# A convolution and wavelet kernel on one core: low-part weights applied to two stacked image rows per matmul, expert kernels streamed from HBM, channel sums and bias moved off their own matmuls

## The chip, the cores and the metric

The kernel runs on one core of a Trainium2 chip. The metric is the time of one execution on the device in microseconds (us), the median over several runs.

## The reference

For each of 16 images (64 channels, 112 x 112), group normalisation over pairs of channels is followed by a 3 x 3 convolution whose weights are a mix of four expert kernels; the mix comes from a small attention on the pooled channels. A second group normalisation is followed by a dual-tree wavelet transform, a complex two-layer mixing of channel blocks, and the inverse transform. Both layers have a residual:

```python
x = x + _L0_conv_ref(_gn(x), conv_w, att_w1, att_w2)   # out = einsum(conv with 4 experts, softmax weights)
x = x + _L1_conv_ref(_gn(x), w1, w2, b1, b2)           # _dtcwt_fwd -> relu mix -> mix + b2 -> _dtcwt_inv
```

## The kernel before

All wide products run on TensorE (PE) in fp16, with each fp32 operand split into a high and a low fp16 part. One image after the other goes through the same stages; a loop over the 16 images (`Fori(0, B)`) is written on every engine, and semaphores tie the engines together.

**Convolution.** `xs` holds the normalised image with a one-pixel border: partitions 0 to 63 the high part of 64 channels, 64 to 127 the low part. `conv_bank(kk, slot)` (line 332) makes 8 output rows in one PSUM bank: the 128 x 128 stationary operand is a piece of `xs` (image positions by high and low channels), the moving operand a piece of `w16`, the weights. For each of 10 input rows and 3 column offsets there are two matmuls on the same piece of `xs`, one with the high part of the weights and one with their low part: 60 matmuls of 64, 128 or 192 columns, 9216 columns in all. There are 14 banks to an image. Bank 0 is computed at the end of the image before (`first_bank`), banks 1 to 3 are written out one after the other, and banks 4 to 13 run in a hardware loop of five iterations with two banks each (`pairs(pe, 4, NCONV, conv)`, line 601). In that loop the address of the stationary operand depends on the loop counter, so an instruction of PE's queue computes it into a register first: the profile names it FUSED_REGOPS (the order of the program: ISA), an *address step* below. ScalarE (ACT) casts each bank to fp16 and squares it, VectorE (DVE) makes the low part `x1` and measures the next image's chunk (`bn_stats`), GpSimd (POOL) adds up the squares.

**Sums.** `channel_sums(kk)` (line 327) adds the output of a bank over rows and columns with two 512-column matmuls of ones; eight fp32 matmuls (line 611) sum the squares after the last bank. DVE then picks the group sums (`gn1_steps`, line 851).

**Column steps and mixing** follow, with row steps (`row_step`, line 363) in another hardware loop, partly with an address step for each matmul.

**Inverse.** For each of 8 groups `e` of 4 channels, in two units `p` of 32 channels, PE runs `rows_low`, `rows_high`, `cols_bands` (line 475) and `cols_residual` (line 455). The last opens an output bank with a 448-column matmul for the bias (64 x 112 stationary `b2U`, line 461) and adds `x1` with 8 matmuls of 112 columns (line 465).

**Queues.** SyncE (SP) issues every DMA in program order: in `store_and_split` (line 264), after each `e` the output is stored (line 270), after odd `e` a chunk of the next image is stacked into `xs` by four DMAs (`stack_chunk`, line 257) and another chunk is loaded (`load_chunk`, line 238). All four expert kernels lie in `k_cw`; DVE mixes them in `kernel_steps` (line 837), two operations after each `e` of unit 1.

Of the kernel before, what the change touches and what calls it, by code (L numbers as in the profile page):

```python
# [40 lines left out]
def _constants():  # L41
# [35 lines left out]
    c["icol"] = np.concatenate([g0h, g0l, g1h, (S5 * S5 * np.eye(H)).astype(np.float16)], 1)  # L77
# [12 lines left out]
    uc, v = np.zeros((64, H), np.float32), np.zeros((64, EG, W), np.float16)  # L90
    for part in range(4):
        for cc in range(EG):
            for q in range(4):
                r = 16 * part + 4 * cc + q
                uc[r] = S5 * 2 * s * u[q]
                v[r, cc] = split(S5 * t[q])[part % 2]
    c["b2u"], c["b2v"] = uc, v.reshape(64, EG * W)
# [15 lines left out]
    pg = (np.arange(UNITS)[None] * PC + (np.arange(128) % C // 2)[:, None]) // 2  # L113
    c["pick"] = (pg[:, :, None] == np.arange(C // 2)).astype(np.float32).reshape(128, UNITS * C // 2)
# [10 lines left out]
def dynconv_dtcwt_kernel(nc, A, out):  # L125
# [8 lines left out]
    with ctx:  # L134
        def sb(name, shape, dt):
            return ctx.enter_context(nc.sbuf_tensor(name, shape, dt))

        loads = ("colf", "rowf", "lowf", "icol", "ilh", "ihh", "b2u", "b2v", "m1s", "m2s", "selg", "selc", "diag",
                 "pick", "gsel", "half", "b1", "b2", "aw1", "aw2", "cw")
# [6 lines left out]
        b2U = sb("b2U", [64, C // EG, H], fp16)  # L146
        ones16 = sb("ones16", [128, 128], fp16)
# [6 lines left out]
        x1w = sb("x1", [W, 2 * C * H + SPILL], fp16)  # L154
        x1 = x1w[:, 0:2 * C * H].rearrange("p (a c h) -> p a c h", a=2, c=C)
# [18 lines left out]
        Iw = sb("I", [W, 2, 4 * EG * H + SPILL], fp16)  # L174
        I = Iw[:, :, 0:4 * EG * H].rearrange("p s (a c l h) -> p s a c l h", a=2, c=EG, l=2)
        O = sb("O", [H, 2, EG, W], fp32)
        wc = sb("wc", [128, TAPS], fp32)
        w16 = sb("w16", [128, 2, TAPS], fp16)
# [4 lines left out]
        junk = sb("junk", [128, C // 2], fp32)  # L183
# [14 lines left out]
        names = """weights_in stats_in consts_in bst_done pads setup_chain bias_image bias_hi bias_rest bias_lo chunk_norm chunk_hi chunk_lo  # L198
            a_chain groups pow0 att1 logits expd
            conv_done x1_lo sq_done acc_done x1_last sums_done sumsq_done m0_diag g_chain pow1 scale_row  # L200
# [4 lines left out]
        xs_in = [ctx.enter_context(nc.semaphore(f"xs_in{s}")) for s in range(2)]  # L205
        x0_in = [ctx.enter_context(nc.semaphore(f"x0_in{q}")) for q in range(NCH)]
# [9 lines left out]
        A_MOMENTS, A_VARIANCE, A_POOLED, A_HIDDEN, A_LOGITS, A_LINKS = 2, 6, 8, 9, 12, 21  # L216
        G_POW, G_SCALES, G_BIAS, G_ROWS, G_LINKS, N_SETUP = 9, 13, 15, 17, 19, 6
# [20 lines left out]
        def _(sp):  # L238
# [17 lines left out]
            def stack_chunk(nn, q):  # L256

                sp.wait_ge(S["chunk_lo"], nn * NCH + q + 1)
                for part in range(2):
                    for f in range(2):  # L260
                        r0 = 1 + f * HALF + q * CH
                        sp.dma_start(xs[64 * part:64 * part + 64, r0:r0 + CH, :],
                                     xring[64 * f:64 * f + 64, q % 2, part, :, :]).then_inc(xs_in[q % 2], 16)

            def store_and_split(n, u, p, after, nn):

                for e in range(NE):
# [22 lines left out]
            for name in late_loads:  # L290
                sp.dma_start(k[name][:], A[name]).then_inc(S["consts_in"], 16)
            sp.wait_ge(S["pads"], 1)
            for q in range(NCH):
                stack_chunk(0, q)
            with sp.Fori(0, B) as b:
# [4 lines left out]
            for s in range(2):  # L300
                sp.wait_ge(xs_in[s], (B + 1) * 64 * XS_CHUNKS[s])
# [4 lines left out]
        def _(pe):  # L306
# [3 lines left out]
            def x1_channel(part, ch):  # L310
                return x1w[:, bass.ds((part * C + ch) * H, LW)]
# [15 lines left out]
            def channel_sums(kk, first=False, last=False):  # L327

                for part in range(2):
                    i = mm(PS[:, 0, :], ones16[0:W, :], x1[:, part, :, bass.ds(kk * ROWS, ROWS)],  # L330
                       start=first and part == 0, stop=last and part == 1, skip_group_check=True)
                return i

            def conv_bank(kk, slot):

                n, last = 0, 6 * (ROWS + 2) - 1
                for row in range(ROWS + 2):
                    lo, hi = max(row - 2, 0), min(row, ROWS - 1)
                    for dx in range(3):
                        w0 = (dx * 3 + lo - (row - 2)) * C  # L340
                        for part in range(2):
                            i = mm(PS[:, 6 + slot, lo * C:(hi + 1) * C], xsw[:, bass.ds((kk * ROWS + row) * WP + dx, LW)],  # L342
                                   w16[:, part, w0:w0 + (hi - lo + 1) * C], start=(n == 0), stop=(n == last),
                                   skip_group_check=True)
                            n += 1
# [110 lines left out]
            def cols_residual(u, p, e):  # L456

                if e >= 2:
                    pe.wait_ge(S["o_ready"], u * NE + e - 1)
                bank = F_BANKS[e % 2]  # L460
                mm(PS[0:H, bank, 0:EG * W], b2U[:, p * NE + e, :], k["b2v"][:], start=True, stop=False,  # L461
                   skip_group_check=True)
                for c in range(EG):
                    for dpart in range(2):
                        mm(PS[:, bank, 112 * c:112 * c + 112], x1_channel(dpart, p * PC + e * EG + c),  # L465
                           k["icol"][:, 336:448], start=False, stop=False, skip_group_check=True)
# [95 lines left out]
            def chunk_in(n, q):  # L562

                pe.wait_ge(xs_in[q % 2], n * (64 * XS_CHUNKS[q % 2]) + 64 * (q // 2 + 1))
# [13 lines left out]
            pe.wait_ge(S["bias_lo"], 1)  # L578
# [681 lines left out]
```

## Time and profile before

| | |
|---|---|
| median of 3 runs | 4186.54 us (4185.98 to 4192.03) |
| profiled execution | 4185.21 us, span 4183.4 us |
| PE busy | 3882.7 us, 93% of the span |
| DVE, ACT, POOL busy | 61%, 50%, 36% |
| granted TensorE clock, mean | 0.993 |
| DMA queue of the program | 196640 packets, 215.51 MB, 20.0% of 16 engines |

The span is the time from the first to the last instruction. A matmul's row shows its own duration with the time in the pipeline; the distance between two starts tells how fast matmuls follow each other. In timeline rows the columns are start, time covered, engine, line, operation, tiles, shape, count, and in brackets how long the engine stood idle before it and who ended that.

### The profile page before, as it was taken

How to read it: one execution, taken by the hardware profiler on the slowest of the kernel's cores; microseconds unless marked ns; L12 is line 12 of the kernel's file. 1: busy time of each engine (PE TensorE's matmuls, PEld its weight loads, DVE VectorE, ACT ScalarE, POOL GpSimd, SP SyncE). 2: the span in 40 equal slices, each digit the busy share in tenths (PEclk: the TensorE clock that was granted, in tenths of full speed). 3: DMA queues.
4: the chain of work that ended last, by engine and by line, in shares of the span. 5: the costliest groups of instructions: out<-in, count | busy, mean ns of one | idle time of the engine just before them, and what ended most of it. 6: DMA issues, size and time to landing. Idle time of an engine off the chain costs nothing.

```text
span 4183.4 us, 161820 instructions
## 1 busy us (share of the span) xinstructions
PE 3882.7 (93%) x63236; PEld 3349.4 (80%) x63236; DVE 2537.9 (61%) x4308; ACT 2074.5 (50%) x3740; POOL 1506.6 (36%) x1193
## 2 busy tenths in 40 slices
PE   5999999999999999999999999999999999999999
PEld 5778887787877788787887878878788787887877
DVE  4765747656476564755747567475674746747476
ACT  2654626546264562645536455363553635536355
POOL 3433424344243432424325243252432424334243
PEclk9999999999999999999999999999999999999999
DMA  4121221212212022220222202222021220212202
GB/s 117 31 75 32 52 70 33 70 30 53 74 39 62 27 53 75 52 53 23 56 71 53 57 19 67 60 53 57 19 75 53 52 62 21 76 45 52 66 25 71
DMA packets 197166, 222.82 MB, mean 53 GB/s; under 512 B 135184, under 2 KB 166816, under 8 KB 196512
## 3 DMA queue, kind: packets, MB, share of 16 engines
q1 hardware_dynamic: 196640, 215.51, 20.0%
q8 instruction: 366, 6.00, 0.6%
q14 instruction: 160, 1.31, 0.1%
HBM read 108.49 MB, written 51.38 MB: 38 GB/s over the span
## 4 chain that ended last, share of the span: by engine, by line
issue 46%; POOL 25%; PE 24%; DVE 2%; POOLq 1%; ACT 1%; SPq 0%; DMA 0%; DVEq 0%
POOL R L1143 11%; POOL Y L1135 6%; PE PS L452 5%; PE PS L475 4%; POOL TL L1162 4%; PE PS L342 4%; POOL RP L1153 3%; PE PS L438 2%; PE PS L465 2%; PE PS L447 2%; PE PS L461 1%; ACT rt L666 1%; DVE R L775 1%; PE PS L416 1%; PE PS L360 1%
## 5 line engine op out<-in xcount | busy, mean ns | idle before, releaser
L342 PEld LDWEIGHTS PS<-w,xs 128*128 (+1 forms) x13500 | 953.0, 99 | 150.3 <-issue 110.8
L342 PE MATMUL PS<-w,xs 128*128 128x192 f16 (+2 forms) x13500 | 980.3, 233 | 82.3 <-issue 72.8
L1143 POOL TENSOR_TENSOR R<-rt,R 128x672 f16<-128x672 f32 x416 | 607.5, 1460 | 712.8 <-DVE R L939 712.8
L641 ACT CAST x<-PS 112x512 f32 (+1 forms) x224 | 131.3, 586 | 897.4 <-PE PS L342 897.4
L775 DVE TENSOR_TENSOR Y<-PS,Y 128x256 f32 (+3 forms) x896 | 457.1, 552 | 194.3 <-ACT Y L674 193.1
L775 DVE TENSOR_TENSOR x<-PS,x 112x512 f32 (+1 forms) x224 | 154.9, 692 | 688.2 <-ACT Y L647 641.6
L666 ACT ACTIVATE rt<-PS,b1s 128x448 f32<-128x448 f32 (+1 forms) x896 | 435.9, 537 | 199.9 <-POOL R L1143 145.6
L1147 POOL TENSOR_TENSOR xring<-xc,xring 128x896 f16<-128x896 f32 x112 | 205.0, 1830 | 847.7 <-ACT xring L697 847.7
L1135 POOL TENSOR_TENSOR Y<-Y 112x512 f32<-112x512 f32 x208 | 264.4, 1271 | 647.8 <-ACT Y L647 647.8
L395 PE MATMUL PS<-Z,m1w 64*128 64x336 f16 x5376 | 465.4, 303 | 22.8 <-ACT rt L666 17.8
L932 DVE SCALAR_TENSOR_TENSOR Z<-PS,scol,Z 128x672 f16<-128x672 f32 x448 | 408.4, 915 | 115.0 <-ACT Z L658 109.5
L688 ACT CAST I<-PS 112x896 f16<-112x896 f32 x256 | 232.0, 906 | 433.6 <-PE PS L452 433.6
L775 DVE TENSOR_TENSOR I<-PS,I 112x896 f16<-112x896 f32 x256 | 279.0, 1090 | 252.5 <-ACT I L688 252.5
L452 PE MATMUL PS<-k_ihh,Y 128*128 128x112 f16 x6144 | 418.0, 213 | 0.0
L379 PE MATMUL PS<-k_rowf,T 112*128 112x224 f16 x1792 | 417.3, 262 | 0.3
L409 PEld LDWEIGHTS PS<-m2w,R 128*64 128x64 f16 x10752 | 221.0, 112 | 239.8 <-issue 158.7
L658 ACT ACTIVATE Z<-PS,scol 128x672 f16<-128x672 f32 x448 | 368.2, 823 | 87.5 <-PE PS L379 82.1
L376 PE MATMUL PS<-k_rowf,T 112*128 112x112 f16 x1792 | 367.8, 215 | 28.5 <-DVE Z L932 14.5
L416 PE MATMUL PS<-m2w,R 128*128 128x128 f16 x5376 | 377.9, 220 | 0.0
L409 PE MATMUL PS<-m2w,R 128*64 128x64 f16 x10752 | 276.3, 198 | 107.3 <-POOL R L1143 41.9
L395 PEld LDWEIGHTS PS<-Z,m1w 64*128 64x128 f16 x5376 | 257.8, 94 | 142.0 <-issue 51.1
L651 ACT CAST T<-PS 112x448 f16<-112x448 f32 x512 | 261.4, 533 | 216.7 <-PE PS L360 215.3
(125 smaller groups left out, 7168.4 us busy)
## 6 DMA issues: line engine op xcount, KB each, us to landing
xc<-in_x SPq DMA_DIRECT2D x448, 224.0 KB, 3.5
xs<-xring SPq DMA_DIRECT2D x476, 114.0 KB, 2.4
out<-O SPq DMA_DIRECT2D x256, 196.0 KB, 2.5
Y<-in_x SPq DMA_DIRECT2D x14, 224.0 KB, 5.8
k_cw<-in_cw SPq DMA_DIRECT2D x1, 1152.0 KB, 5.2
xc<-in_m1raw SPq DMA_DIRECT2D x1, 256.0 KB, 2.7
rt<-in_m2raw SPq DMA_DIRECT2D x1, 128.0 KB, 2.6
k_m1s<-in_m1s SPq DMA_DIRECT2D x1, 128.0 KB, 2.6
```

Of the source, the lines that this page charges most:

```text
L342: i = mm(PS[:, 6 + slot, lo * C:(hi + 1) * C], xsw[:, bass.ds((kk * ROWS + row) * WP + dx, LW)], w16[:, part, w0:w0 + (hi - lo + 1) * C], ...
L379: i = mm(o[:, 112:336], high, f[:, 0:224], start=False, stop=(part == 1), skip_group_check=True)
L395: i = mm(PS[:, 2 + jj, 0:JG * RW], m1w[r, p, hp, wpart, :], mv, start=(n == 0), stop=(n == 5))
L409: mm(o1[64 * hp:64 * hp + 64], R[:, slot, dpart, jj, 0:64], m2w[:, p, wpart, 64 * hp:64 * hp + 64], start=(jj == 0 and dpart + wpart == 0) ...
L416: i = mm(o2, R[:, slot, dpart, jj, 64:192], m2w[:, p, wpart, :], start=(jj == 0 and dpart + wpart == 0), stop=(jj == 2 * JG - 1 and dpart ...
L452: i = mm(hi, Y2w[:, bass.ds(((dpart * 2 + hp) * PC + ch) * W, LW)], k["ihh"][:, f * 224 + hp * 112:f * 224 + hp * 112 + 112], start=False, ...
L658: nc.scalar.activation(Z[:, slot, 0, :, :], PS[:, banks:banks + JG, 0:ZW], ACT.Copy, scale=scol[:, p:p + 1]).then_inc(S["z_hi"], 1)
L666: ins = nc.scalar.activation(rt[:, :, :, :].rearrange("p (j q) b i -> p q j (b i)", j=JG)[:, :, :, c0:c1], PS[:, 2:4, 0:JG * RW].rearrange ...
L775: return v.tensor_tensor(o, a, b_, op)
L932: v.scalar_tensor_tensor(Z[:, slot, 1, :, :], PS[:, banks:banks + JG, 0:ZW], scol[:, p:p + 1], Z[:, slot, 0, :, :], ALU.mult, ALU.subtract ...
L1135: v.tensor_tensor(acc, acc, sq[:, slot, :], ALU.add).then_inc(S["acc_done"], 1)
L1143: v.tensor_tensor(bands(slot, 1), rt[:, :, :, :], bands(slot, 0), ALU.subtract).then_inc(S["r_lo"], 1)
```

## The change

1. The products of the low-part weights with x's low part are dropped, and those with x's high part are made two image rows at a time. A new tile `xp` holds the high part of an even row on partitions 0 to 63 and of the next odd row on 64 to 127; the moving operand is `wpair`, four row taps wide. A bank has 30 matmuls on `xs` as before and 15 on `xp` (128 or 256 columns): 45 matmuls, 7680 columns.
2. `xp` is filled by four more DMAs for each chunk.
3. The experts' kernels are streamed: two slots `cw`, a DMA for each expert, issued on SP behind the stores of unit 1 (`next_expert`).
4. `channel_sums` goes. DVE reduces each bank over its rows, POOL adds that up, and nine fp32 matmuls of one column follow the last bank; the next bank of a PSUM slot now waits for DVE's reduction (`x1_sum`) where it waited for `x1_lo`.
5. The bias lies on partitions 112 to 127 of `x1`, put there once by 16 small DMAs, and its pattern under the identity in `irest`: the 448-column matmul goes.

```diff
-            def channel_sums(kk, first=False, last=False):
-                for part in range(2):
-                    i = mm(PS[:, 0, :], ones16[0:W, :], x1[:, part, :, bass.ds(kk * ROWS, ROWS)], ...
             def conv_bank(kk, slot):
                 for row in range(ROWS + 2):
                     lo, hi = max(row - 2, 0), min(row, ROWS - 1)
                     for dx in range(3):
                         w0 = (dx * 3 + lo - (row - 2)) * C
-                        for part in range(2):
-                            i = mm(PS[:, 6 + slot, lo * C:(hi + 1) * C], xsw[:, bass.ds((kk * ROWS + row) * WP + dx, LW)],
-                                   w16[:, part, w0:w0 + (hi - lo + 1) * C], start=(n == 0), stop=(n == last),
+                        mm(PS[:, 6 + slot, lo * C:(hi + 1) * C], xsw[:, bass.ds((kk * ROWS + row) * WP + dx, LW)],
+                           w16[:, w0:w0 + (hi - lo + 1) * C], start=(row == 0 and dx == 0), stop=False, ...
+                for m in range(ROWS // 2 + 1):
+                    lo, hi = max(2 * m - 2, 0), min(2 * m + 1, ROWS - 1)
+                    t0 = lo - (2 * m - 2)
+                    for dx in range(3):
+                        i = mm(PS[:, 6 + slot, lo * C:(hi + 1) * C], xpw[:, bass.ds((kk * (ROWS // 2) + m) * WP + dx, LW)],
+                               wpair[:, dx, t0:t0 + hi - lo + 1, :], start=False, stop=(m == ROWS // 2 and dx == 2), ...
...
                 def conv(kk, o, t):
+                    pe.wait_ge(S["x1_sum"], b * NCONV + kk - 1)
                     conv_bank(kk, o)
-                    pe.wait_ge(S["x1_lo"], b * NCONV + kk)
-                    channel_sums(kk - 2)
...
             def cols_residual(u, p, e):
-                mm(PS[0:H, bank, 0:EG * W], b2U[:, p * NE + e, :], k["b2v"][:], start=True, stop=False, ...
                 for c in range(EG):
-                    for dpart in range(2):
-                        mm(PS[:, bank, 112 * c:112 * c + 112], x1_channel(dpart, p * PC + e * EG + c), k["icol"][:, 336:448], ...
+                    ch = p * PC + e * EG + c
+                    mm(PS[:, bank, 112 * c:112 * c + 112], x1w[:, bass.ds(ch * H, LW)], k["irest"][:], start=(c == 0), ...
+                    mm(PS[:, bank, 112 * c:112 * c + 112], x1_channel(1, ch), k["irest"][0:W, :], start=False, ...
...
             def stack_chunk(nn, q):
+                for odd in range(2):
+                    for f in range(2):
+                        m0 = (f * HALF + q * CH) // 2 + 1 - odd
+                        sp.dma_start(xp[64 * odd:64 * odd + 64, m0:m0 + CH // 2, :],
+                                     xring[64 * f:64 * f + 64, q % 2, 0, 1 - odd:CH:2, :]).then_inc(xs_in[q % 2], 16)
+            def next_expert(nn, e):
+                sp.wait_ge(S["a_chain"], nn * A_LINKS + A_EXPERTS + e)
+                load_expert((e + 2) % NEXP)
...
             def store_and_split(n, u, p, after, nn):
+                    if p == 1 and e < NEXP:
+                        next_expert(nn, e)
...
+            for e in range(NEXP):
+                next_expert(0, e)
+            sp.wait_ge(S["bias_lo"], 1)
+            for part in range(4):
+                for c in range(EG):
+                    sp.dma_start(rows[H + 4 * part:H + 4 * part + 4, :, c, :], bias_parts[...]).then_inc(S["bias_rows"], 16)
...
+                if last:
+                    dve.wait_ge(S["sq_done"], (b + 1) * NCONV)
+                v.tensor_reduce(bank_sum[:, slot, :], PS[0:W, 6 + slot, :].rearrange("p (r c) -> p c r", r=ROWS), AX.X, ALU.add)\
+                    .then_inc(S["x1_sum"], 1)
```

`kernel_steps` on DVE now takes one expert after each of `e` = 0 to 3 of unit 1, then the high parts at 4 and the two halves of `wpair` at 5. Its wait for an expert (`cw_in`) is new.

On PE, at the head of the hardware loop over banks 4 to 13, the program before has (ISA and REGISTER_ALU are address steps or loop bookkeeping, L342 the convolution):

```order
L232 ISA
L342 REGISTER_ALU
L342 MATMUL PS<-w16,xs 128x64 x2
L342 ISA
L342 MATMUL PS<-w16,xs 128x64 x2
L342 ISA
L342 MATMUL PS<-w16,xs 128x64 x2
```

and the changed one, at the same place (L366 are the matmuls on `xs`):

```order
L239 ISA
L366 ISA [waits x1_sum]
L366 MATMUL PS<-w16,xs 128x64
L366 ISA
L366 MATMUL PS<-w16,xs 128x64
L366 ISA
L366 MATMUL PS<-w16,xs 128x64
```

Where one address step served two matmuls, each matmul now has its own; the bank goes on in the same way through the matmuls on `xp` (L372), so a bank in the loop has 45 address steps where it had 30 (and two more for the sums).

On SP, around the stacking of chunk 4 after `e` = 1 of unit 1, the program before has:

```order
L268 REGISTER_ALU
L269 ISA [waits o_ready]
L269 DMA out<-O 112x4x112
L258 REGISTER_ALU
L262 DMA xs<-xring 64x912 [waits chunk_lo]
L262 DMA xs<-xring 64x912 x3
L243 DMA xc<-in_x 64x896 x2
```

and the changed one:

```order
L288 REGISTER_ALU
L289 ISA [waits o_ready]
L289 DMA out<-O 112x4x112
L265 REGISTER_ALU
L269 DMA xs<-xring 64x912 [waits chunk_lo]
L269 DMA xs<-xring 64x912 x3
L274 DMA xp<-xring 64x4x114 x4
L250 DMA xc<-in_x 64x896 x2
L282 REGISTER_ALU
L278 DMA cw<-in_cw 128x576 [waits a_chain]
```

The load of an expert (here expert 3) stands last, behind eight stacking DMAs and two chunk loads.

## Rows read from the trace of the kernel before

**Rows 1.** The page, busy time, share and instructions of each engine.

```profile
PE 3882.7 (93%) x63236; PEld 3349.4 (80%) x63236; DVE 2537.9 (61%) x4308; ACT 2074.5 (50%) x3740; POOL 1506.6 (36%) x1193
```

**Rows 2.** Timeline of PE, convolution of one image.

```profile
2377.96 8.29 PE L342 MATMUL PS<-w,xs 128*128 128x192 f16 x96 [2.95 <-issue]
...
2386.52 4.15 PE L342 MATMUL PS<-w,xs 128*128 128x64 f16 x60
2390.51 0.60 PE L330 MATMUL PS<-x,ones 112*128 112x512 f16 x2
2390.95 4.15 PE L342 MATMUL PS<-w,xs 128*128 128x64 f16 x60
...
2399.83 4.50 PE L342 MATMUL PS<-w,xs 128*128 128x64 f16 x60
...
2436.27 1.03 PE L330 MATMUL PS<-x,ones 112*128 x4
```

**Rows 3.** Stretches of equal length, L342 alone: span, busy (count) of PE and PEld, clock.

```profile
2399.79:2400.32 0.53, 0.49 (x8) 0.47 (x8) 1.00 0.00 0
2373.33:2373.86 0.53, 0.52 (x13) 0.53 (x14) 1.00 0.06 17
```

**Rows 4.** Line 342, the instructions of PE's queue: count, minimum, median, maximum ns.

```profile
L342 PEldq FUSED_REGOPS  x4720: 46/46/79, 66.4 to 3985.5; - x197
```

**Rows 5.** Timeline of PE, row step in the hardware loop, one address step per matmul.

```profile
2219.99 0.27 PE L379 MATMUL PS<-k_rowf,T 112*128 112x224 f16 x1
2220.11 0.22 PE L376 MATMUL PS<-k_rowf,T 112*128 112x112 f16 x1
2220.24 0.27 PE L379 MATMUL PS<-k_rowf,T 112*128 112x224 f16 x1
```

**Rows 6.** The same row step's matmuls outside the loop, no address steps.

```profile
126.76 0.21 PE L376 MATMUL PS<-k_rowf,T 112*128 112x112 f16 x1
126.81 0.26 PE L379 MATMUL PS<-k_rowf,T 112*128 112x224 f16 x1
```

**Rows 7.** Timeline of DVE behind the last bank of an image.

```profile
2438.48 0.69 DVE L861 TENSOR_REDUCE gst<-PS 128x32 f32<-128x512 f32 x1 [0.17 <-PE PS L330]
2439.21 0.68 DVE L857 SCALAR_TENSOR_TENSOR junk<-gst,k_pick 128x32 f32<-128x32 f32 x1
...
2446.27 4.34 DVE L775 TENSOR_TENSOR T<-PS,T 112x448 f16<-112x448 f32 x8
```

**Rows 8.** Timeline of PE, inverse of unit 1.

```profile
2359.80 1.15 PE L475 MATMUL PS<-k_icol,I 112*128 112x112 f16 x20
2360.88 0.39 PE L461 MATMUL PS<-k_b2v,b2U 64*112 64x448 f16 x1
2361.20 0.57 PE L465 MATMUL PS<-k_icol,x 112*128 112x112 f16 x8
...
2363.77 1.15 PE L475 MATMUL PS<-k_icol,I 112*128 112x112 f16 x20
```

**Rows 9.** Timelines of SP's queue and of DVE, inverse of unit 1.

```profile
2347.39 3.15 SPq L262 DMA_DIRECT2D xs<-xring  x4
2355.32 2.43 SPq L262 DMA_DIRECT2D xs<-xring  x4
2350.56 2.64 DVE L843 SCALAR_TENSOR_TENSOR wc<-k_cw,sm,wc 128x576 f32<-128x576 f32 x2
```

**Rows 10.** The page, DMA issues: KB each, median us from issue to landing.

```profile
xc<-in_x SPq DMA_DIRECT2D x448, 224.0 KB, 3.5
xs<-xring SPq DMA_DIRECT2D x476, 114.0 KB, 2.4
```

**Rows 11.** Timelines of SP's queue and of PE, the start of the program.

```profile
30.45 24.94 SPq L262 DMA_DIRECT2D xs<-xring  x28
44.66 14.88 PE L342 MATMUL PS<-w,xs 128*128 128x64 f16 x180 [9.50 <-DVE w L775]
```

**Rows 12.** A stretch at an image's start: span, busy by engine, clock, DMA.

```profile
2378.40:2381.60 3.20, 3.20 (x23) 3.04 (x22) 0.63 (x1) 0.00 (x0) 0.00 (x0) 0.50 0.03 8
```

More of the change, by code:

```diff
@@ L89, in _constants @@
     t = [(G0 + G1).T @ e, (G0 + G1).T @ o, G1.T @ e, G1.T @ o]
-    uc, v = np.zeros((64, H), np.float32), np.zeros((64, EG, W), np.float16)
+    uc, rest = np.zeros((64, H), np.float32), np.zeros((128, W), np.float16)
+    rest[0:H] = S5 * S5 * np.eye(H)
     for part in range(4):
[L92 to L97, printed above, removed]
+        for q in range(4):
+            for cc in range(EG):
+                uc[16 * part + 4 * cc + q] = S5 * 2 * s * u[q]
+            rest[H + 4 * part + q] = split(S5 * t[q])[part % 2]
+    c["b2u"], c["irest"] = uc, rest
     m1 = np.zeros((2, 2, 2, 2))
@@ L205, in dynconv_dtcwt_kernel @@
         xs_in = [ctx.enter_context(nc.semaphore(f"xs_in{s}")) for s in range(2)]
+        cw_in = [ctx.enter_context(nc.semaphore(f"cw_in{s}")) for s in range(2)]
         x0_in = [ctx.enter_context(nc.semaphore(f"x0_in{q}")) for q in range(NCH)]
@@ L291, in _ @@
                 sp.dma_start(k[name][:], A[name]).then_inc(S["consts_in"], 16)
+            for e in range(2):
+                load_expert(e)
             sp.wait_ge(S["pads"], 1)
@@ L601, in _ @@
                 pairs(pe, 4, NCONV, conv)
-                channel_sums(NCONV - 2)
                 pe.wait_ge(S["m0_diag"], b + 1)
@@ L605, in _ @@
                 pe.wait_ge(S["x1_lo"], (b + 1) * NCONV)
[L606 removed]
+                pe.wait_ge(S["x1_sum"], (b + 1) * NCONV - 1)
                 for s in range(4):
                     column_step(u0, 0, s, S1_BANKS[s], 0)
+                column_step(u0, 0, 4, S1_BANKS[0], 4)
                 pe.wait_ge(S["acc_done"], (b + 1) * NCONV)
+                mm(PS[0:C, 1, 0:1], acc_sum[:], ones32[:, 0:1], start=True, stop=True, skip_group_check=True)
                 for r in range(ROWS):
[L611 to L613 removed]
+                    i = mm(PS[0:C, 1, 1:2], acc[:, r * C:(r + 1) * C], ones32[:, 0:1], start=(r == 0), stop=(r == ROWS - 1),
+                           skip_group_check=True)
+                i.then_inc(S["sums_done"], 1)
+                for s in range(5, 8):
+                    column_step(u0, 0, s, S1_BANKS[s % 4], 4)
+                pe.wait_ge(S["g_chain"], b * G_LINKS + G_SUMS)
+                for p in range(UNITS):
+                    i = mm(PS[:, 1, 8 + 2 * p:10 + 2 * p], k["pick"][:, p * 128:(p + 1) * 128], csum[:], start=True, stop=True,
+                           skip_group_check=True)
+                i.then_inc(S["group_sums"], 1)
+                for s in range(8, NS1):
                     column_step(u0, 0, s, S1_BANKS[s % 4], 4)
@@ L848, in kernel_steps, with expert @@
-                for op in ops:
-                    link(op)
-                    yield
+                taps = wc[:].rearrange("p (d n) -> p d n", d=3)
+                high = w16[:].rearrange("p (d n) -> p d n", d=3)
+                pair = wpair[:, :, :, :].rearrange("p d t c -> p d (t c)")
+                def expert(e):
+                    dve.wait_ge(cw_in[e % 2], (nn * 2 + (e // 2 + 1)) * 16)
+                    if e == 0:
+                        link(lambda: v.tensor_scalar(wc[:], cw[:, 0, :], AW[:, 0:1], None, ALU.mult))
+                    else:
+                        link(lambda: v.scalar_tensor_tensor(wc[:], cw[:, e % 2, :], AW[:, e:e + 1], wc[:], ALU.mult, ALU.add))
@@ new lines, in kernel_steps @@
+                link(lambda: v.reciprocal(RSUM, SUM))
+                link(lambda: v.tensor_scalar(AW, EXPD, RSUM, None, ALU.mult))
+                for e in range(NEXP):
+                    expert(e)
+                    yield
+                link(lambda: v.scalar_tensor_tensor(mid, k["diag"][:], SD, mid, ALU.mult, ALU.add))
+                link(lambda: v.tensor_copy(w16[:], wc[:]))
+                yield
+                link(lambda: tt(pair[0:C, :, 0:3 * C], taps[0:C], high[0:C], ALU.subtract))
@@ L1114, in small1 @@
                             steps[0] = kernel_steps(nn, link)
-                        for _ in range(2):
-                            next(steps[0], None)
+                        next(steps[0], None)
                 inverse(u1, 1, nn, small1)
```

129 lines of the change are left out of this document (63 added, 66 removed).

## The prediction

> **What bounds the kernel now.** The page's first part comes first: PE is busy for 93% of the span [rows 1], so a matmul taken away should count in full unless something else sets PE's pace where it stood. The timeline of PE over one image's convolution shows that pace. A bank written out takes 2390.51 − 2386.52 = 3.99 us, the two sum matmuls behind it 2390.95 − 2390.51 = 0.44 us [rows 2]. The hardware loop over banks 4 to 13 runs from 2390.95 to about 2436.7 (the last row's first two matmuls belong to it): 45.75 us, 9.15 us for an iteration of two banks with their sums. The bank that follows a turn of the loop covers 4.50 us where the first one covers 4.15 [rows 2]; the reader is to ask why the same 60 matmuls take 0.35 us longer.
>
> The answer is in two views that the page doesn't lead to. In equal stretches of 0.53 us at the same clock, the head of a bank behind a turn of the loop starts 8 matmuls, that of a bank written out 13 [rows 3]. Both are 64-column and 128-column matmuls with the same operands, and the only difference is the address steps: line 342 has 4720 of them [rows 4], 295 for each image, that is 30 for each of ten banks but for a few that other instructions carry. Eight matmuls are four address steps, so one costs PE's queue about 0.53 / 4 = 0.13 us, with two matmuls in its shadow. The address step's own 46 ns [rows 4] is only a part of that. With one matmul to an address step it is no cheaper: in the row step inside its loop the starts are 0.12 and 0.13 us apart [rows 5], while outside the loop the same 112-column matmul is followed by the next after 0.05 us [rows 6]. So I read 0.12 to 0.14 us for an address step, whatever hangs on it. Before, that is hidden: 30 x 0.13 = 3.9 us against 3.99 us of matmuls.
>
> **The change, part by part** (for one image; 16 images).
>
> *The loop over banks 4 to 13.* A bank keeps 7680 of 9216 columns, 3.99 x 7680 / 9216 = 3.33 us of matmuls. But it has 45 address steps, 45 x 0.13 = 5.85 us: the queue, not the array, now sets the pace. Price bounds: 0.12 us (rows 5's shorter distance), 0.14 (rows 3's stretch with its edges); I take 0.13, the middle, which both views give. The turn of the loop, before 0.35 us beyond the hidden part, is now fully bare, and the wait for `x1_sum` is an instruction more: 0.6 us for an iteration, an estimate between 0.35 and 0.9. An iteration is 2 x 5.85 + 0.6 = 12.3 us against 9.15; five of them are **+15.75 us**. The new wait at a bank's head costs nothing: it asks for the bank before last, and DVE's added reduction (0.69 us, the same size as L861 [rows 7]) and POOL's small addition have a whole bank of 5.9 us as cover. The fetch gap at an image's start (2.95 us [rows 2]) stays.
>
> *Four banks written out* (0 to 3) have no address steps and gain what the columns say: 4 x (3.99 − 3.33) = **−2.65**. Two sums behind banks 2 and 3: 2 x 0.44 = **−0.9** [rows 2]. The sums inside the loop are already in its 9.15 us.
>
> *Behind the last bank* DVE sets the pace: it reduces, picks and evicts column steps without a break up to the eight in 4.34 us [rows 7]. Gone are the 0.69 us reduction, four picks (0.68 us the first, with its wait; some 0.25 the others) and a 0.2 us reduction, about 2.3; new are the wait for ACT's last square (about 0.7), the bank reduction (0.69) and two small copies (0.3). **−0.6**; should the new sums on PE come later than the fifth column step, nothing is left of it.
>
> *The bias matmul.* The bands' 20 matmuls take 20 x 0.05 from 2359.80, to about 2360.79; the residual begins at 2361.20 [rows 8]. So the bias costs 0.41 us, more than its 0.32 between starts, since its loading doesn't overlap. PE is not waiting there, so 15 of 16 count (the first one of unit 1 stands in a wait): **−6.2**. A group of this unit then takes 3.97 − 0.41 = 3.55 us [rows 8].
>
> *Streaming the experts.* Loads and the 64-row subtractions lie beside other work but for one. Expert 3's load stands on SP behind a store (0.4 us and loop bookkeeping, some 0.75 together), eight stacking DMAs and two chunk loads. Four stacking DMAs took 3.15 us at that place, and 2.43 without a wait, 0.61 each [rows 9]. Counted from the second output: 0.75 + 3.15 + 4 x 0.61 + 2 x 0.6 + 0.6 = 8.1 us to the issue's end, and 3.5 us to land (the price of a chunk load [rows 10]): 11.6. DVE wants it after 2 x 3.55 = 7.1 plus an output of 0.6. So DVE stands 4 us, and behind it wait the expert itself (2.64 / 2 = 1.3 us [rows 9]), a normalisation and the sixth group's low part. PE has some 2.5 us more until it needs that low part, which leaves **+1.5** (bounds 0 and 3). Waits in SP's program order thus hold DVE, and DVE holds PE.
>
> *Sum:* 15.75 − 2.65 − 0.9 − 0.6 − 6.2 + 1.5 = +6.9 for an image, **+110 us** for 16.
>
> *Start of the program,* once. Stacking 28 DMAs took from 30.45 to 55.4 [rows 11]; 56 at 0.61 to 0.64, with SP the bound, end at about 66. Now PE's first bank waits for more: experts 2 and 3 are loaded only then (3.5 us and two mixing steps of 1.3), and behind them 16 bias DMAs (10 us, 2.4 to land [rows 10]). First bank at 66 + 7 + 1.2 + 10 + 2.4 = 87 us against 44.66. On the other side, the first three banks took 14.88 us instead of 12.0 and another wait followed [rows 11], some 5 us that the late start spares. **+37**, bounds 20 and 50.
>
> Together +147 us. The profiled execution took 4185.2 us (1.3 below the median of the runs), so **4332 us**.
>
> **A rule that speaks the other way.** By the Trainium skill, "TensorE: Matmul & The Clock Gate", section "Wait — 56ns, not 53.3ns?", a warm matmul follows the last after N / 2.4 GHz plus about 2.5 ns, and never sooner than 25 ns. By that every bank would fall to its columns' time, in the loop too, and the kernel would be near 3900 us (the first rival below). The banks written out follow it; rows 3 and 5 say that matmuls with an address step of their own don't.
>
> **The rivals.**
>
> *The address steps are hidden (faster).* If a step with one matmul cost less than that matmul, the loop would gain too: 14 x 0.66 = 9.3, 12 x 0.44 = 5.3, and 0.6 and 6.2 as above, less 1.5: −19.9 for an image, −318, with the start **3904 us**. For it speaks PE's share [rows 1]; against it rows 3 and 5. It decides below a step of 0.08 us. Chance 0.08.
>
> *The step is cheaper than read, and all cancels (no change).* The loop has 450 steps for an image and 3.0 us of turns; the other terms give 2.65 + 0.9 + 0.6 + 6.2 − 1.5 = 8.85 us back, and the start takes 37 / 16 = 2.3 us of that. The total stands still where 450 p + 3.0 = 45.75 + 8.85 − 2.3, at p = 0.11 us. Rows 5's distances begin at 0.12, with PE behind a queue that was just drained. Chance 0.03 within 0.2% of 4186.5, about what a measurement can tell from no change, and 0.03 for a little faster, near **4150**.
>
> *The clock falls (slower still).* In the loop PE's array would work 3.33 of 5.95 us. Behind the idle 2.95 us of an image's start the granted clock is 0.50 [rows 12], the 1.2 GHz level. If it fell in the loop, a bank would take 2 x 3.33 = 6.7 us instead of 5.95, at most 0.75 x 160 = 120 us more: **4450 us** if throughout. No row shows a loop of this kind. Chance 0.08.
>
> *DVE stands longer for experts.* Each further us is 16 us; it is in the range.
>
> **How the numbers follow.** The forecast has 0.78. The step's bounds (0.12 and 0.14) are −72 and +72 us, 450 x 0.01 x 16; the experts ±24, the start ±15, bias and turn together ±25. These rarely add up in full: 4255 to 4405, which also takes in most of a clock that falls for a part of the loop. Left outside are the two faster rivals and the worst of the clock, 0.2. Slower by over 0.2%: 0.78 + 0.08; I give 0.86. No change 0.03, faster 0.11.
>
> **What would show it.** In the changed profile: the loop over banks 4 to 13 lasts about 61 us, with matmuls of 64 to 192 columns all about 0.13 us apart; a bank written out takes 3.3 us; PE's busy share falls in the convolution; DVE waits some 4 us for a DMA of `cw` in unit 1, and PE 1 to 2 us behind it; the residual follows the bands at once; the first bank starts near 87 us. The forecast is wrong if the loop's matmuls start closer than 0.11 us, if the clock stands at 0.50 through it, or if DVE finds its experts in time.

## The result

The change makes the kernel slower: 4429.07 us (median of 4 runs, 4426.03 to 4431.55) against 4187.27 us before (4185.98 to 4192.03). The ratio is 1.0575, its 95% interval 1.0557 to 1.0593. The profiled execution has a span of 4424.2 us, 240.8 more than before (4183.4). The forecast was 4332 us, 4255 to 4405: the sign and the main cause are right, the time lies 24 us above the range.

The page of the profile after, in the line that answers to [rows 1], and the shares of the chain of work that ended last, before and after:

```profile
PE 3974.1 (90%) x59253; PEld 3294.0 (74%) x59253; DVE 2656.7 (60%) x4421; ACT 2074.4 (47%) x3740; POOL 1583.4 (36%) x1420
issue 46%; POOL 25%; PE 24%; DVE 2%; POOLq 1%; ACT 1%; SPq 0%; DMA 0%; DVEq 0%
PE 36%; issue 30%; POOL 18%; SPq 6%; DVE 4%; DMA 3%; ACT 2%; POOLq 1%; DVEq 0%; ACTq 0%
```

PE has 3983 matmuls fewer and is busy for 91.4 us more. "issue" is time in which an engine waited for nothing that the profile shows. It falls from 46% to 30% although every matmul of the loop now has an address step, so this share is no measure of the steps; the timelines below are.

**Where the time went.** The table gives the mean of images 2 to 15, each stage being the distance between the starts of two first matmuls: the one on `m0d` behind the last bank, mix1 of unit 0, the high rows of unit 0, mix1 of unit 1, the high rows of unit 1, the next image's first bank, and `m0d` again.

| stage, us for an image | before | after | forecast of the difference | difference |
|---|---|---|---|---|
| convolution | 70.79 | 82.02 | | +11.23 |
| columns | 14.85 | 15.61 | +11.6 with the convolution | +0.76 |
| mixing, both units | 105.11 | 105.19 | 0 | +0.08 |
| inverse of unit 0 | 38.65 | 36.78 | −3.3 (eight biases) | −1.87 |
| inverse of unit 1 | 28.80 | 31.09 | −1.4 (seven biases, experts +1.5) | +2.29 |
| sum | 258.20 | 270.68 | +6.9 | +12.5 |

Sixteen times 12.5 is 200 us. The first bank starts at 85.89 us (87 forecast, 44.66 before [rows 11]) and brings the rest. The convolution and the columns together came out 0.4 us above the forecast, but in part because errors cancel (see below); what is missing in the sum is in the two inverses, 5.1 us for an image.

The timeline of PE after, convolution of one image (columns as in [rows 2]).

```profile
2528.62 3.33 PE L366 MATMUL PS<-w,xs 128*128 128x64 f16 x30 [3.33 <-DMA xp<-xring]
...
2533.59 2.16 PE L366 MATMUL PS<-w,xs 128*128 128x64 f16 x30
2535.58 1.48 PE L372 MATMUL PS<-wpair,xp 128*128 128x128 f16 x15
2536.90 2.16 PE L366 MATMUL PS<-w,xs 128*128 128x64 f16 x30
...
2558.97 4.00 PE L366 MATMUL PS<-w,xs 128*128 128x64 f16 x30
2562.91 2.08 PE L372 MATMUL PS<-wpair,xp 128*128 128x128 f16 x15
2565.45 4.06 PE L366 MATMUL PS<-w,xs 128*128 128x64 f16 x30 [0.46 <-issue]
2569.45 2.08 PE L372 MATMUL PS<-wpair,xp 128*128 128x128 f16 x15
2571.59 4.03 PE L366 MATMUL PS<-w,xs 128*128 128x64 f16 x30
...
2603.03 0.43 PE L628 MATMUL PS<-m0d,ones 64*128 64x64 f32 x2 [0.15 <-issue]
```

The same 45 matmuls take 2536.90 − 2533.59 = 3.31 us written out and 2571.59 − 2565.45 = 6.14 us in the loop. The loop starts at 2540.21 and ends at 2603.03: 62.8 us, where it was 45.75.

At an image's start PE stands once, at bank 1, for 3.33 us. Before, it stood twice: at bank 1 and again 24 matmuls later, which is the gap of 2.95 us of [rows 2]. The waits of PE (us in total, times, longest) have two for each of 15 images before, and one in run 11 below:

```profile
2373.34 1.67 PE L342 MATMUL PS<-w,xs 128*128 128x64 f16 x24 [2.62 <-issue]
PE PS L342 <- issue: 72.8, 30, 3.2
PE PS L373 <- issue: 42.3, 15, 3.2
```

In the changed kernel the view puts most of these gaps down to a DMA of `xp` that ended in them. Run 6, which stacks no `xp` there, has them too, as "issue". Gaps of over 1 us add up to 4.9 us for an image before and 3.1 after. What makes them, and why one is gone, was not tested.

The timelines after in unit 1's inverse of one image: PE at the bands (L504) and around them, with the windows view of two stretches behind the wait (span, busy and count of PE, PEld, DVE, ACT and POOL, granted clock, DMA share, GB/s).

```profile
2500.76 1.15 PE L504 MATMUL PS<-k_icol,I 112*128 112x112 f16 x20
...
2504.32 1.15 PE L504 MATMUL PS<-k_icol,I 112*128 112x112 f16 x20
2505.30 0.21 PE L492 MATMUL PS<-k_irest,x 128*128 128x112 f16 x1
...
2514.26 1.14 PE L504 MATMUL PS<-k_icol,I 112*128 112x112 f16 x20 [2.65 <-DVE I L809]
...
2515.65 1.22 PE L467 MATMUL PS<-RP,TL 112*128 112x112 f16 x12
...
2519.43 1.15 PE L504 MATMUL PS<-k_icol,I 112*128 112x112 f16 x20
```

```profile
2515.75:2519.16 3.41, 3.41 (x41) 3.41 (x38) 3.38 (x5) 0.00 (x0) 0.77 (x1) 0.50 0.67 148
2519.20:2522.00 2.80, 2.80 (x54) 2.80 (x52) 2.05 (x3) 0.91 (x1) 0.00 (x0) 1.00 0.95 249
```

A group takes 2504.32 − 2500.76 = 3.56 us where it took 3.97 [rows 8], as forecast. But PE then stands 2.65 us for DVE, and 1.5 us behind this wait the granted clock falls to 0.50, the 1.2 GHz level, for 3.4 us: the next group takes 2519.43 − 2514.26 = 5.17 us. The half clock stands at this place in 13 of the 16 images, and in none of the kernel before.

What DVE and SP's queue do there (the same timelines; SPq is the queue's own).

```profile
2506.47 0.61 DVE L1009 SCALAR_TENSOR_TENSOR O<-PS,crow 112x448 f32<-112x448 f32 x1
2511.63 0.82 DVE L884 SCALAR_TENSOR_TENSOR wc<-cw,sm,wc 128x576 f32<-128x576 f32 x1 [4.55 <-DMA cw<-in_cw]
2512.37 0.74 DVE L837 TENSOR_SCALAR xc<-xc,sm 128x896 f32<-128x896 f32 x1
2513.02 1.08 DVE L809 TENSOR_TENSOR I<-PS,I 112x896 f16<-112x896 f32 x1
```

```profile
2500.13 0.32 SPq L289 DMA_DIRECT2D out<-O  x1
2500.56 2.43 SPq L269 DMA_DIRECT2D xs<-xring  x4
2503.03 3.21 SPq L274 DMA_DIRECT2D xp<-xring  x4
2506.34 1.19 SPq L250 DMA_DIRECT2D xc<-in_x  x2
2507.64 0.52 SPq L278 DMA_DIRECT2D cw<-in_cw  x1
```

Expert 3's load is issued behind eight stacking DMAs and two chunk loads, at 2508.16, and DVE goes on 3.5 us later. It stood for 4.55 us; then come the expert, a normalisation and the low part for which PE waits. The waits of the whole run (us in total, times, longest) name a second one beside it: the normalisation L837 now waits for its chunk, for which no wait at all is listed before.

```profile
DVE wc L884 <- DMA cw<-in_cw: 111.4, 17, 32.7
PE PS L504 <- DVE I L809: 60.6, 48, 4.0
DVE xc L837 <- DMA xc<-in_x: 56.6, 32, 2.6
```

### The profile page after: what moved, and what is told of

Same layout as the page of the kernel before. It is cut to its first block, busy times and chain, and to the rows that moved or that the text cites. A ratio compares the mean times of both kernels' runs of the same rounds, so it can differ in the third digit from the quotient of the medians.

```text
span 4424.2 us, 156856 instructions
## 1 busy us (share of the span) xinstructions
PE 3974.1 (90%) x59253; PEld 3294.0 (74%) x59253; DVE 2656.7 (60%) x4421; ACT 2074.4 (47%) x3740; POOL 1583.4 (36%) x1420
## 3 DMA queue, kind: packets, MB, share of 16 engines
q14 instruction: 161, 1.32, 0.1%
## 4 chain that ended last, share of the span: by engine, by line
PE 36%; issue 30%; POOL 18%; SPq 6%; DVE 4%; DMA 3%; ACT 2%; POOLq 1%; DVEq 0%; ACTq 0%
PE PS L366 17%; POOL R L1187 11%; PE PS L372 9%; POOL TL L1206 4%; POOL RP L1197 3%; PE PS L481 3%; SPq L274 2%; SPq L269 2%; PE PS L504 2%; DMA cw<-in_cw 1%; PE PS L476 1%; PE PS L467 1%; DMA xp<-xring 1%; DVE I L809 1%; ACT rt L700 1%
## 5 line engine op out<-in xcount | busy, mean ns | idle before, releaser
L366 PE MATMUL PS<-w,xs 128*128 128x192 f16 (+2 forms) x6750 | 804.0, 241 | 134.7 <-DMA x<-I 50.7
L366 PEld LDWEIGHTS PS<-w,xs 128*128 (+1 forms) x6750 | 611.8, 99 | 327.0 <-issue 123.0
L372 PE MATMUL PS<-wpair,xp 128*128 128x256 f16 (+1 forms) x3375 | 435.0, 260 | 0.3 <-issue 0.3
L372 PEld LDWEIGHTS PS<-wpair,xp 128*128 (+1 forms) x3375 | 314.5, 98 | 98.0 <-issue 0.5
```

What stands on the lines that cost most here:

```text
L372: i = mm(PS[:, 6 + slot, lo * C:(hi + 1) * C], xpw[:, bass.ds((kk * (ROWS // 2) + m) * WP + dx, LW)], wpair[:, dx, t0:t0 + hi - lo + 1, :] ...
```

## The experiments

Theory A: PE's address steps set the loop's pace. Theory B: the stacking DMAs of the row pairs stand on SP ahead of the experts' and the chunks' loads; DVE waits for these, PE for DVE, and the clock falls behind PE's wait. Differences are against the changed kernel (4429 us) unless another is named.

**1. The loop written out.**

```diff
-                pairs(pe, 4, NCONV, conv)
+                for kk in range(4, NCONV):
+                    conv(kk, kk % 2, None)
```

> The changed kernel with its ten looped banks (4 to 13) written out, so that their 45 matmuls have fixed addresses; nothing else differs. Theory A (the address steps of PE's queue set the loop's pace): a bank takes 3.3 us like the four written-out ones instead of 6.1, the stretch of ten banks 33 to 34 us instead of 62.8, so 29 us for an image and 465 us in all: about 3960 us, 3940 to 4010. Rival R1 (the banks wait for their evacuation, which takes some 2.6 us from a bank's end to its sum): hardly any gain, 4350 to 4430. Rival R2 (the longer program starves PE's fetching, as the 2.95 us gap at an image's start): gaps of 1 to 3 us appear in the stretch, and 4050 to 4250 result.

Measured: 3966.43 us (3960.76 to 3969.53), 0.9489 of the kernel before (0.9468 to 0.951). The convolution's stage is 52.18 us where it was 82.02. Timeline of PE, from bank 4, the first that was in the loop, to the matmul behind bank 13:

```profile
2282.33 2.16 PE L366 MATMUL PS<-w,xs 128*128 128x64 f16 x30
2284.32 1.48 PE L372 MATMUL PS<-wpair,xp 128*128 128x128 f16 x15
2285.64 2.16 PE L366 MATMUL PS<-w,xs 128*128 128x64 f16 x30
...
2315.54 0.43 PE L629 MATMUL PS<-m0d,ones 64*128 64x64 f32 x2
```

2285.64 − 2282.33 = 3.31 us for a bank, and 33.2 us for the ten, without a wait or a gap. Theory A holds; in this stretch the evacuation and the longer program cost nothing.

**2. Fewer address steps, the same matmuls.**

```diff
-  xpw[:, bass.ds((kk * (ROWS // 2) + m) * WP + dx, LW)]
+  xpw[:, bass.ds(m * WP + dx, LW)]
```

> The changed kernel with the 15 matmuls on the row pairs reading always the first bank's rows (a fixed address), in the loop too: the loop's banks have 30 address steps instead of 45 with the same 45 matmuls and columns. The low-part term of the convolution is therefore not computed for the right rows. Theory A: 30 steps of 0.13 us and then 15 matmuls at their columns' time (1.3 us) give a bank of 5.2 us instead of 6.1, or down to 4.3 if the queue runs ahead: 145 to 290 us less, 4140 to 4290 us. Rival R1 (the matmuls or waits set the pace, not the address steps): 4410 to 4440, bank still 6.1 us.

Measured: 4128.68 us. Timeline of PE in the loop:

```profile
2402.00 3.04 PE L366 MATMUL PS<-w,xs 128*128 128x64 f16 x30
2404.88 1.48 PE L372 MATMUL PS<-wpair,xp 128*128 128x128 f16 x15
2406.20 3.47 PE L366 MATMUL PS<-w,xs 128*128 128x64 f16 x30
2409.50 1.48 PE L372 MATMUL PS<-wpair,xp 128*128 128x128 f16 x15
2410.82 3.04 PE L366 MATMUL PS<-w,xs 128*128 128x64 f16 x30
```

An iteration takes 2410.82 − 2402.00 = 8.82 us against 62.8 / 5 = 12.56: 30 address steps fewer make 3.74 us, 0.125 each. The 15 matmuls with fixed addresses go at the written-out banks' pace (1.32 us), and the 30 others behind them start closer (2.88 us for 30; 3.30 behind a turn of the loop) than in the changed kernel (3.94), as if the queue had run ahead meanwhile. This is just under the range of theory A, which counted 4140 us with the queue running ahead.

**3. The kernel before, its loop written out.**

```diff
-                pairs(pe, 4, NCONV, conv)
+                for kk in range(4, NCONV):
+                    conv(kk, kk % 2, None)
```

> The kernel before with its ten looped banks written out. Theory A (30 address steps of 0.13 us hidden behind 60 matmuls of 3.99 us, only the turn of the loop bare): an iteration falls from 9.15 us to 2 x (3.99 + 0.44) = 8.87, 5 x 16 x 0.28 = 22 us: 4160 to 4180. Rival (the address steps cost time before the change as well, so that the changed kernel's loss is of another kind): 4000 to 4120. Rival R2 (fetching of the longer program costs): over 4190.

Measured: 4163.08 us (4157.15 to 4165.96), 0.9948 of before (0.9932 to 0.9965), 19 us less. The ten banks up to the matmul on `m0d` fall from 46.26 to 44.78 us: with two matmuls to an address step the steps were covered, all but 0.3 us for a turn of the loop. Written out, the change is worth 4163 − 3966 = 197 us; in the loop it cost 242.

**4. No expert loads.**

```diff
-            for e in range(NEXP):
-                next_expert(0, e)
...
-                    if p == 1 and e < NEXP:
-                        next_expert(nn, e)
...
-                    dve.wait_ge(cw_in[e % 2], (nn * 2 + (e // 2 + 1)) * 16)
+                    dve.wait_ge(cw_in[e % 2], 16)
```

> The changed kernel without any load of experts inside the image loop or behind the stacking at the start: experts 2 and 3 are not computed, the slots of 0 and 1 are used for them, DVE's work is the same. Theory B (expert 3's load stands in SP's queue behind eight stacking DMAs; DVE waits for it, PE behind DVE, and the clock falls to 0.50 behind that): unit 1's inverse falls from 31.1 us to 25 to 27, 70 to 95 us in all with what the start saves: 4335 to 4360 us, no PE wait of 2 to 4 us in unit 1's inverse, one stretch at clock 0.50 less for each image. Rival (the stacking and chunk loads, or DVE's own work, cost PE that time, not the expert): unit 1's inverse stays above 29 us, 4400 to 4425.

Measured: 4370.53 us; unit 1's inverse 28.23. Between theory and rival: the expert's wait is gone, and with it the half clock in unit 1's inverse, but the normalisation's wait for its chunk has grown to 95.8 us in 48 times. The two waits stand in a row on DVE, so the first hid a part of the second.

**5. The expert's load first.**

```diff
                     q = p * SPLIT + e // 2
+                    if p == 1 and e < NEXP:
+                        next_expert(nn, e)
                     if e % 2 and q < NCH:
                         stack_chunk(nn, q)
                         if q + 2 < NCH:
                             load_chunk(after, NCH + q + 2)
-                    if p == 1 and e < NEXP:
-                        next_expert(nn, e)
```

> The changed kernel with one order changed on SP: behind each store of unit 1 the next expert's load is issued ahead of the stacking DMAs and chunk loads, not behind them. Theory B: expert 3's load then starts some 7 us sooner, DVE finds it in time, the 4 to 5 us wait of DVE and PE's wait behind it vanish: 4340 to 4375 us, most of what the run without loads gives. Rival B2 (what was behind now comes late in its turn: the stacking of the last chunk, which the next image's bank 1 waits for, and the chunk loads, which the normalisation waits for): the gain is given back at the image's start, 4400 to 4440.

Measured: 4386.55 us (4381.59 to 4395.01), unit 1's inverse 29.38, unit 0's unchanged (36.72). The waits for chunks:

```profile
DVE xc L837 <- DMA xc<-in_x: 105.9, 48, 4.1
```

A miss, between the two ranges. The expert is there in time; what is late now is the chunk, behind the same eight stackings. Rival B2 is right on the chunk loads, but the loss shows in the inverse and not at the next image's start (convolution 81.77 against 82.02).

**6. No pair stacking in the image loop.** Experts and chunks keep their old order; the counts that are waited for are fitted to it.

```diff
-            def stack_chunk(nn, q):
+            def stack_chunk(nn, q, pairs_too=False):
...
+                if not pairs_too:
+                    return
                 for odd in range(2):
...
-                stack_chunk(0, q)
+                stack_chunk(0, q, True)
```

> The changed kernel without the four stacking DMAs of the row pairs for each chunk inside the image loop (they are issued for the first image alone, so that from the second image on the low-part matmuls of the convolution read the first image's rows); experts are still loaded, in their old place in SP's queue. Theory B (the four further DMAs lengthen what stands on SP ahead of the expert's load and of the chunk loads): DVE's waits for chunks in the normalisation vanish as in the kernel before (3.5 us an image now), its wait for expert 3 falls from 4.8 us to 2 to 2.6, unit 1's inverse from 31.1 to 26 to 28.5 us, unit 0's from 36.8 to 35.5 to 36.3: 4360 to 4395 us. Rival (the waits are made by the experts' loads and by how long the DMAs take to land, whatever stands ahead): the waits stay, 4415 to 4435.

Measured: 4345.65 us, 83 less, below the range of theory B; the stages are as it has them. Unit 1's inverse 27.49, unit 0's 35.98, and the mean granted clock 0.994 where it was 0.986. Its waits:

```profile
DVE wc L886 <- DMA cw<-in_cw: 65.6, 17, 32.3
DVE xc L839 <- DMA xc<-in_x: 0.4, 2, 0.2
```

The normalisation waits no more, and the expert's wait falls from (111.4 − 32.7) / 16 = 4.9 to (65.6 − 32.3) / 16 = 2.1 us. The half clock is gone from unit 1's inverse. Theory B holds for the normalisation's wait and for 2.8 us of the expert's: they come from the four DMAs that the change put into SP's queue for each chunk. The other 2.1 us of the expert's wait stay. (The values taken off, 32.7 and 32.3, belong to the start of the program.)

**7. Both loads first.** As 5, and in `stack_chunk`:

```diff
                 sp.wait_ge(S["chunk_lo"], nn * NCH + q + 1)
+                if after is not None and q + 2 < NCH:
+                    load_chunk(after, NCH + q + 2)
                 for part in range(2):
```

> The changed kernel with two orders changed on SP: the next expert's load ahead of the stacking, as in the run with the expert first, and the next chunk's two loads ahead of the chunk's eight stacking DMAs. All DMAs are still issued. Theory B: the loads are then issued as early as in the kernel before or earlier, DVE waits neither for experts nor for chunks, unit 1's inverse falls to 25.5 to 27 us (29.4 with the expert first alone) and unit 0's to 35.3 to 36.3: 4325 to 4355 us. Rival B2 (eight stacking DMAs and two loads fill SP and the DMA queues anyway, so the wait moves to ACT's reuse of the ring or to the next image's first banks): 4370 to 4390.

Measured: 4381.15 us, in the range of rival B2. The inverses fall about as theory B has it, to 27.15 and 35.98 us, but the convolution rises from 82.02 to 84.11. Timelines of SP's queue, DVE and PE at an image's start:

```profile
2500.76 3.52 SPq L276 DMA_DIRECT2D xp<-xring  x4
2504.56 1.65 SPq L291 DMA_DIRECT2D out<-O  x2
2506.92 9.35 SPq L250 DMA_DIRECT2D xc<-in_x  x6
...
2512.63 0.63 DVE L832 BATCH_NORM_STATS2 bst<-xc 128x448 f32 x1 [6.71 <-DMA xc<-in_x]
...
2514.50 3.23 PE L366 MATMUL PS<-w,xs 128*128 128x64 f16 x30 [3.89 <-DVE bank_sum L961]
```

The inverse is 4 us shorter, but the last stackings end no sooner (27.6 us behind the unit's first expert load, 27.2 in the changed kernel), and the next image's first chunk loads stand behind them. DVE waits 6.71 us for one before it evacuates the second bank, and PE 3.89 us for that. The convolution takes back 2.1 of the 4.7 us that the inverses gain.

**8. Written out, both loads first:** the edits of 1 and 7.

> The changed kernel with the ten banks written out and both orders on SP changed (experts' and chunks' loads ahead of the stacking). Theories A and B together: 3966 us less what the two orders give in the looped kernel, 75 to 110 us: 3860 to 3895. If the two overlap, because the stacking of the last chunks now comes late for a convolution that is 30 us shorter, 3900 to 3950.

Measured: 3907.28 us (3903.97 to 3910.89), 0.934 of before (0.9324 to 0.9356). The convolution takes 54.30 us against 52.18 in run 1: the overlap that the expectation named second.

**9. Pairs stacked from ACT's queue**, loads in their old order; SP's four DMAs for each chunk go out of the image loop. In ACT's inverse, behind its evacuations:

```diff
+                    if q < NCH:
+                        if e % 2 == 0:
+                            act.wait_ge(S["chunk_hi"], nn * NCH + q + 1)
+                        stack_pairs(act, q, e % 2)
+                        if p == 0 and e == NE - 2:
+                            stack_pairs(act, q, 1)
```

> The changed kernel with the stacking of the row pairs inside the image loop issued from ACT's queue, two DMAs behind each evacuation that follows the chunk's high part, in place of SP's; experts and chunk loads stand in SP's queue in their old order. All DMAs are issued, as many bytes move. Theory B in its narrow form (SP's queue of issues, not the transfers, holds the expert and the chunk loads): as without the pair stacking, unit 1's inverse 27 to 28.5 us, unit 0's 35.8 to 36.5: 4340 to 4375 us. Rival (the transfers themselves, 57 KB for each chunk in short pieces, delay the loads): inverse of unit 1 over 29.5, 4395 to 4430. Rival B3 (four issues of 0.6 us on ACT hold its evacuations, for which PE has 1.6 us a group to spare): waits of PE for ACT in both inverses, 4375 to 4400.

Measured: 4396.64 us, in the range of rival B3. Unit 1's inverse is 28.40, at the upper end of theory B, and the normalisation's wait has gone from the list although as many bytes move (228 KB for a chunk; the 57 KB of the expectation are one of its four DMAs). But unit 0's inverse rises from 36.78 to 37.70, and the mixing behind it by 0.5.

**10. The same, written out and loads first:** the edits of 1, 7 and 9.

> The changed kernel with all three: ten banks written out, experts' and chunks' loads ahead of the stacking on SP, row pairs stacked from ACT's queue. Against the run with the first two alone (3907 us) theory B says that SP's queue is 2.5 us shorter for each chunk, so the image's first chunk loads are issued sooner and the convolution falls from 54.3 to 52 us for an image, the inverses stay: 3855 to 3885. Rival B3 (ACT's evacuations are held): 3900 to 3940.

Measured: 3916.4 us (3914.81 to 3921.77), 9 more than run 8; the intervals of the two against the kernel before overlap, so the stages decide. The convolution falls to 51.91 as theory B says, and unit 0's inverse rises from 35.98 to 38.87 by rival B3. Timeline of ACT and its queue in unit 0:

```profile
2135.59 2.15 ACTq L248 DMA_DIRECT2D xp<-xring  x2
2137.84 0.97 ACT L693 CAST T<-PS 112x448 f16<-112x448 f32 x2 [2.29 <-issue]
...
2155.21 2.83 ACTq L248 DMA_DIRECT2D xp<-xring  x4
2158.16 1.53 ACT L700 ACTIVATE Z<-PS,scol 128x672 f16<-128x672 f32 x2 [2.98 <-PE PS L415]
```

In these rows an issue takes 0.7 to 1.1 us, in which ACT starts no instruction of its own, and in unit 0 ACT has no such time: it evacuates column steps there, and the last four issues stand ahead of the evacuation of the next unit's first row step.

**11. Pairs from ACT in unit 1 alone**, those of unit 0 from SP again, otherwise as 10.

```diff
-                    if q < NCH:
+                    if p == 1 and q < NCH:
```

> As the last run, but the row pairs of unit 0's four chunks are stacked from SP again and only those of unit 1's three from ACT, since ACT lost 2.9 us of unit 0's inverse, where it evacuates column steps too. Expected from the stages measured so far: unit 0's inverse back at 36.0 us, unit 1's 27.3, the convolution 52 (ACT's queue frees SP where the next image's first loads stand), 236 us an image against 238.45 with the loads first alone: 3865 to 3880 us. Rival: the loads of the next image were late because of all seven chunks' stacking, and the convolution stays near 54: 3900 to 3912.

Measured: 3865.81 us (3863.62 to 3867.94), 0.9238 of before (0.9222 to 0.9253). The stages are as expected: 35.98, 27.13 and 52.01 us. This version beats both kernels.

By the Trainium skill, "DMA: Bandwidth & Descriptors", section "Issuing engines are not separate DMA queues", issuing from several engines saves only the sequencer's time to start each DMA, "which is usually small relative to the DMA itself". Here the same bytes move in either order, and moving the issues gains 2.3 us of convolution against run 8 (54.30 to 52.01), but the time of an issue isn't small: for a row pair's DMA it is 0.62 us on SP, and the DMA lands 2.2 us after it (medians of the changed kernel).

## Why the prediction was right or wrong

**The loop: right in its mechanism, 1.3 us too short.** "45 x 0.13 = 5.85 us" for a bank is 6.14 between turns (0.136 a step), an iteration 12.56 us where 12.3 stood, the loop 62.8 where the forecast comes to 61.5; run 2 gives 0.125 a step, so the bounds of 0.12 and 0.14 hold. The rival of hidden steps (3904) and that of a cheaper step (4150) are out. Run 1 shows that nothing else held the loop.

**The rest of the convolution and the columns: near by luck.** The columns were to fall by 0.6 us and rose by 0.76; DVE stands 0.93 us there for a column step's high part from ACT, which the forecast hadn't. Against these 1.4 us and the loop's 1.3 stand 2.3 us that the forecast hadn't either: outside the loop the convolution got 5.8 us shorter, where 2.65 + 0.9 = 3.55 stood. That the gap at an image's start stays as it is was wrong: there were two gaps, 4.9 us in all, and one of 3.1 is left. The two sum matmuls behind the loop, 0.44 us, had been left out of the sum too.

By the Trainium skill, "TensorE: Matmul & The Clock Gate", section "Wait — 56ns, not 53.3ns?", a bank's 7680 columns and 45 matmuls would take 7680 / 2.4 GHz + 45 x 2.5 ns = 3.31 us, an estimate from the page's figures. That is what the written-out banks take, and not what the loop's take.

**Written-out banks, bias for a group, first bank: right.** 3.31 us (3.33 forecast), 0.41 us for a bias matmul, 85.89 us (87). In the sum for the start "+ 1.2" has no row behind it; SP's queue shows the stacking to 67.2, the experts' loads to 73.0 and the bias DMAs to 84.1 us, where the sum had 66, 74.2 and 84.2.

**The clock in the loop: no fall.** In the stretch from 2561 to 2562 us, inside the loop, the granted clock is 1.00, and in no image does it fall in the loop. It falls at the gap of an image's start, as before, and now behind PE's wait in unit 1's inverse; the forecast looked for a new fall only in the loop.

**Streaming the experts: the step that failed.** The term was +1.5 us (bounds 0 and 3); the waits behind it cost 4.7 us, by which run 7's inverses are shorter (3.94 and 0.80). That is 3.2 of the 5.1 us that the forecast missed in the inverses. It was right as far as DVE: "8.1 us to the issue's end, and 3.5 us to land" are 2508.16 − 2499.95 = 8.2 (L1009 of the second output ends at 2499.95) and 3.5; "DVE stands 4 us" is 4.55. Then "PE has some 2.5 us more ..., which leaves +1.5 (bounds 0 and 3)" is too small in three ways.
- PE's slack is 1.7 us: the bands that would start at 2504.32 + 2 x 3.56 = 11.44 started at 14.26, 2.8 us late out of 4.55.
- The wait of 2.65 us brings the half clock with it: the next group takes 5.17 us instead of 3.56, 1.6 more. The forecast had no such term, although [rows 12] showed the half clock behind idle time of PE, there two gaps of 2.62 and 2.95 us. In runs 4 and 6 to 11, where these waits are gone or shorter, no half clock stands in unit 1's inverse; in run 5 it stands there in 5 of 16 images.
- The chunk loads stand behind the same eight DMAs. Only the expert's wait was costed; the normalisation's (56.6 us in all) takes 0.8 us of unit 0's inverse, and when the expert alone is moved it takes back more than half of unit 1's gain (run 5).

Without the pair stacking (run 6) the inverses are 3.60 and 0.80 us shorter, 4.4 of the 4.7 us.

**The bias for an image: too large, the other 1.9 us.** "15 of 16 count: −6.2". In run 7, where PE hardly waits in the inverses, they are 4.3 us shorter than before (1.65 in unit 1, 2.67 in unit 0). In unit 0 the distances between the bands fall by 0.41 six times and by 0.2 once; the first residual stands in the mixing, behind a wait. In unit 1 the last groups don't gain in full. That DVE's two subtractions on 64 rows, 1.5 us there, are the cause was not tried.

So 16 x (5.1 + 0.4) = 88 us of the 97 by which the forecast fell short are in these terms; some 2 are in the start, and the rest lies in the first and last images and between runs.

## What to carry to other kernels

In a hardware loop, count the address steps of PE's queue beside the columns: here a moving address per matmul costs about 0.13 us, so halving the matmuls per address made a shorter list of matmuls take longer, and writing the loop out gave the gain that the columns promised. When a change adds DMAs to a queue in program order, cost every load that stands behind them, not only the new one, and follow the wait to the engine that bounds; moving them to another engine's queue paid only where that engine had the time of the issues to spare. When a wait of PE grows, look at the granted clock behind it too. And when a stage comes out as forecast, check its parts: here a gain that was not forecast hid two errors.

## What the runs showed of the hardware

- Matmuls with an address step of their own followed each other after 0.136 us on the mean of a bank (6.14 us for 45), written out after 0.074 (3.31).
- A turn of the loop shows a gap of 0.46 us, and queue time is given back: after 15 matmuls with fixed addresses the next 30 address steps took 2.88 us instead of 3.94 (run 2), which fits a queue of PE that works ahead over matmuls that need no step.
- A wait of 2.65 us of PE was followed by a granted clock of 0.50 for 3.4 us; in run 6, where the waits are at most 0.6 us, the mean clock is 0.994 instead of 0.986.
- The 448 issues from ACT in run 10 took 0.60 us at the least, 0.63 in the median and 2.13 at the most; in the rows shown, ACT started no instruction of its own meanwhile.
